# One measuring for two norms, and terms paired on Pool, in the second Mamba block of a four-layer network

## The edit

1. The two norms that follow each other are measured once. With v the variance of the stream, the first norm's root is (v+eps)^(-1/2) and that of both together is (v(1+eps)+eps^2)^(-1/2); Pool takes both powers in one operation on eight columns. ScalarE writes the rows twice, by either root; the singly normed ones are turned back by a new product ("s") and copied by ScalarE into the block's `src`.
2. Of every four terms the first two are added by Pool before TensorE adds them up: 12 identity products for 16 terms, all into bank 2 (before: banks 2 and 4 by turns).
3. The bank that this frees makes a third one for u*B, and TensorE may broadcast two terms ahead of the scan rather than one.
4. The product with silu(z), the addition of the norm of h and the addition into the stream go from VectorE to Pool.
5. The two silus of a chunk stand side by side in ScalarE's list.
6. The order is planned anew: chunks 44 units apart (46), terms 2.75 (2.85) from 46 on (60), the norms' stages spaced by 1.6 (1.3), the four first feed-forward products 3.2 apart (1.5), the stage 4 units later and the following feed-forward 128 units after the last chunk's begin (134).

```diff
+    flat_once = main[:, 6, :]
...
-            eng.tensor_scalar(rstd[:, k, 0, :], means[:, k, :, 1], EPS, None, ALU.add).then_inc(s.norm_veps)
+            z = eng.tensor_scalar(rstd[:, k, 0, 0:TPC], means[:, k, :, 1], EPS, None, ALU.add)
+            if m.twin:
+                z = eng.tensor_scalar(rstd[:, k, 0, TPC:2 * TPC], means[:, k, :, 1], 1.0 + EPS, EPS * EPS, ALU.mult, ALU.add)
+            z.then_inc(s.norm_veps)
...
+            w = 2 * TPC if m.twin else TPC
+            eng.tensor_tensor(rstd[:, k, 1, 0:w], rstd[:, k, 0, 0:w], minus_half[:, 0:w], ALU.pow).then_inc(s.norm_pow)
...
+            if m.twin:
+                eng.wait_ge(*m.twin())
+                for t in range(TPC):
+                    sl = slice(t * TILE, (t + 1) * TILE)
+                    eng.activation(flat_once[:, sl], psum[:, b, sl], ACT.Copy, scale=rstd[:, k, 1, t:t + 1])
...
-    MB_US, STATE_US, STATES_AT, PACE = 46.0, 2.85, 60.0, 1.3
+    MB_US, STATE_US, STATES_AT, PACE = 44.0, 2.75, 46.0, 1.6
...
-    T_MB = m2_at[-1] - 28.0
+    T_MB = m2_at[-1] - 24.0
...
-        return psum[:, 7 if q % 2 else 3, :]
+        return psum[:, (3, 7, 4)[q % 3], :]
...
-        norms.append(Norm(t0, ("s", i), lambda c=c: chunk(c), x_ready[c], None, lambda i=i: src_of(i),
-                          (lambda i=i: mb_dve(i - LANES, "x")) if i >= LANES else (lambda: ma_dve(7, "x")), None, None, PACE, True))
-        norms.append(Norm(t0 + 14.0, ("h", i), lambda i=i: src_of(i), lambda i=i: normed(("s", i)), None, None, None,
-                          col("n1g"), col("n1b"), PACE, True))
...
+        norms.append(Norm(t0, ("h", i), lambda c=c: chunk(c), x_ready[c], None, None, None, col("n1g"), col("n1b"), PACE, True,
+                          (lambda i=i: mb_pe(i - 1, "s")) if i else (lambda: (s.m1_z2, 128))))
...
+                if name == "s":
+                    eng.wait_ge(*norm_scaled(norm_no["h", i]))
+                    for t in range(TPC):
+                        sl = slice(t * TILE, (t + 1) * TILE)
+                        z = eng.transpose(bank[:, sl], flat_once[:, sl], ident)
...
+            eng.activation(src_of(i), misc_bank(i, "s"), ACT.Copy).then_inc(sem)
...
+    def pool_mb(eng, chunks):
+        for i in chunks:
+            c, src, xc = ACROSS[i], src_of(i), xc_of(i)
+            yield mb_at[i] + 97.0
+            eng.wait_ge(*mb_dve(i, "yd"))
+            eng.tensor_tensor(xc, xc, sz_of(i), ALU.mult).then_inc(s.mb_yz)
+            yield mb_at[i] + 120.0
+            eng.wait_ge(*normed(("m", i)))
+            eng.tensor_tensor(src, src, xn(("m", i)), ALU.add).then_inc(s.mb_addm)
+            yield mb_at[i] + 180.0
+            eng.wait_ge(*mb_dve(i, "fb"))
+            eng.tensor_tensor(chunk(c), chunk(c), src, ALU.add).then_inc(s.mb_x)
+
+    def term_no(q):
+
+        return 12 * (q // NS) + 3 * (q % NS // 4) + (1, 1, 2, 3)[q % 4]
...
     def pe_state_zb(eng):
-        for q, i, n, when in state_items(-1.6):
+        for q, i, n, when in state_items(-3.2):
...
+            elif q == 2:
+                eng.wait_ge(s.m2_done, 8)
             else:
-                eng.wait_ge(s.st_h, q - 1)
+                eng.wait_ge(s.st_h, q - 2)
...
-            eng.tensor_tensor(cc_of(q), cc_of(q), da_of(q), ALU.mult).then_inc(s.st_y)
+            y = eng.tensor_tensor(cc_of(q), cc_of(q), da_of(q), ALU.mult)
+            if q % 4 >= 2:
+                y.then_inc(s.st_y)
+            else:
+                y.then_inc(s.st_half)
+            if q % 4 == 1:
+                eng.wait_ge(s.st_half, 2 * (q // 4 + 1))
+                eng.tensor_tensor(cc_of(q), cc_of(q), cc_of(q - 1), ALU.add).then_inc(s.st_y)
...
+            if q % 4 == 0:
+                continue
...
-            eng.matmul(acc_of(i), ident, cc_of(q), start=n == 0, stop=n == NS - 1).then_inc(s.st_acc)
+            eng.wait_ge(s.st_y, term_no(q))
+            eng.matmul(psum[:, 2, :], ident, cc_of(q), start=n == 1, stop=n == NS - 1).then_inc(s.st_acc)
...
-    plan_moe2(mb_at[-1] + 134.0)
+    plan_moe2(mb_at[-1] + 128.0)
```

More of the change, by code:

```diff
@@ L83 @@
 lane_dve0 lane_dve1 lane_dve2 lane_dve3 lane_dve4
-st_da st_zb st_db st_h st_keep st_y st_acc
+st_da st_zb st_db st_h st_keep st_half st_y st_acc mb_yz mb_addm mb_x
 st_c_out st_c_in0 st_c_in1 st_c_in2 st_c_in3 st_c_in4 st_c_in5 st_c_in6
@@ L87 @@
 Sems = namedtuple("Sems", SEMS)
-Norm = namedtuple("Norm", "at key src ready pair dst free gain bias pace centred", defaults=(1.0, False))
+Norm = namedtuple("Norm", "at key src ready pair dst free gain bias pace centred twin", defaults=(1.0, False, None))
 def weave(programs):
@@ L156, in build @@
     routerr = at("router_w_r", [P, 2 * NRW], F32R)
-    minus_half = at("minus_half", [P, TPC], F32)
+    minus_half = at("minus_half", [P, 2 * TPC], F32)
     euler = at("euler", [P, TPC], F32)
@@ L167, in build @@
     means = at("norm_means", [P, 2, TPC, 2], F32)
-    rstd = at("norm_rstd", [P, 2, 2, TPC], F32)
+    rstd = at("norm_rstd", [P, 2, 2, 2 * TPC], F32)
     w0n = at("attn0_weights", [P, N0_COLS], F32)
@@ L1988, in m2_acc @@
         if cc == 8:
-            return 4, mb_dve(7, "yd")
+            return 4, (s.st_h, NS * NC_)
         if cc == 12:
@@ L2019, in build @@
     LANES = 5
-    MB_US, STATE_US, STATES_AT, PACE = 46.0, 2.85, 60.0, 1.3
+    MB_US, STATE_US, STATES_AT, PACE = 44.0, 2.75, 46.0, 1.6
     NS = 16
-    T_MB = m2_at[-1] - 28.0
+    T_MB = m2_at[-1] - 24.0
     mb_at = [T_MB + MB_US * i for i in range(NC_)]
-    MB_PE = numbered("x z d bc dt out f0 f1 f2 f3 g fe")
-    MB_ACT = numbered("tail cv silu sz d cr b0 abs m b1 exp ln b2 oc h0 h1 h2 h3")
-    MB_DVE = numbered("conv r0 r1 dl u yd yz addm addf fb x")
+    MB_PE = numbered("s x z d bc dt out f0 f1 f2 f3 g fe")
+    MB_ACT = numbered("sc tail cv silu sz d cr b0 abs m b1 exp ln b2 oc h0 h1 h2 h3")
+    MB_DVE = numbered("conv r0 r1 dl u yd addf fb")
     def lane_base(lane, names):
@@ L2070, in cc_of @@
         return wa_t[:, 23 + k, :] if k < 5 else nat_t[:, k - 5, :]
-    def acc_of(i):
-        return psum[:, 4 if i % 2 else 2, :]
     c_rows, folded = wa_t[64:96, 16, :], w1n[:, 1024:1024 + P]
     def zb_of(q):
-        return psum[:, 7 if q % 2 else 3, :]
+        return psum[:, (3, 7, 4)[q % 3], :]
     def hid_of(o):
         return wa_t[:, 28 + o, :]
-    MISC = (("x", 30.0, "dve", "conv"), ("z", 31.5, "act", "sz"), ("d", 39.0, "act", "d"), ("bc", 42.5, "dve", "r0"),
-            ("dt", 44.5, "act", "m"), ("out", 114.8, "act", "oc"), ("f0", 162.0, "act", "h0"), ("f1", 163.5, "act", "h1"),
-            ("f2", 165.0, "act", "h2"), ("f3", 166.5, "act", "h3"), ("g", 169.0, "dve", "addf"), ("fe", 193.5, "dve", "fb"))
+    MISC = (("s", 12.0, "act", "sc"), ("x", 16.0, "dve", "conv"), ("z", 17.5, "act", "sz"), ("d", 25.0, "act", "d"),
+            ("bc", 28.5, "dve", "r0"), ("dt", 30.5, "act", "m"), ("out", 99.7, "act", "oc"), ("f0", 139.0, "act", "h0"),
+            ("f1", 142.2, "act", "h1"), ("f2", 145.4, "act", "h2"), ("f3", 148.6, "act", "h3"), ("g", 151.5, "dve", "addf"),
+            ("fe", 176.5, "dve", "fb"))
     misc = []
@@ L2100, in build @@
         t0 = mb_at[i]
-        norms.append(Norm(t0, ("s", i), lambda c=c: chunk(c), x_ready[c], None, lambda i=i: src_of(i),
-                          (lambda i=i: mb_dve(i - LANES, "x")) if i >= LANES else (lambda: ma_dve(7, "x")), None, None, PACE, True))
-        norms.append(Norm(t0 + 14.0, ("h", i), lambda i=i: src_of(i), lambda i=i: normed(("s", i)), None, None, None,
-                          col("n1g"), col("n1b"), PACE, True))
-        xn_uses.append((t0 + 14.0, ("h", i), lambda i=i: mb_pe(i, "z")))
-        norms.append(Norm(t0 + 122.5, ("m", i), lambda i=i: sz_of(i), lambda i=i: mb_act(i, "oc"), None, None, None,
+        norms.append(Norm(t0, ("h", i), lambda c=c: chunk(c), x_ready[c], None, None, None, col("n1g"), col("n1b"), PACE, True,
+                          (lambda i=i: mb_pe(i - 1, "s")) if i else (lambda: (s.m1_z2, 128))))
+        xn_uses.append((t0, ("h", i), lambda i=i: mb_pe(i, "z")))
+        norms.append(Norm(t0 + 106.0, ("m", i), lambda i=i: sz_of(i), lambda i=i: mb_act(i, "oc"), None, None, None,
                           col("mg"), col("mb"), PACE, True))
-        xn_uses.append((t0 + 122.5, ("m", i), lambda i=i: mb_dve(i, "addm")))
-        norms.append(Norm(t0 + 147.0, ("f", i), lambda i=i: src_of(i), lambda i=i: mb_dve(i, "addm"), None, None, None,
+        xn_uses.append((t0 + 106.0, ("m", i), lambda i=i: (s.mb_addm, i + 1)))
+        norms.append(Norm(t0 + 124.0, ("f", i), lambda i=i: src_of(i), lambda i=i: (s.mb_addm, i + 1), None, None, None,
                           col("n2g"), col("n2b"), PACE, True))
-        xn_uses.append((t0 + 147.0, ("f", i), lambda i=i: mb_pe(i, "g")))
-        norms.append(Norm(t0 + 180.0, ("e", i), lambda i=i: src_of(i), lambda i=i: mb_dve(i, "addf"), None, None, None,
+        xn_uses.append((t0 + 124.0, ("f", i), lambda i=i: mb_pe(i, "g")))
```

(85 more changed lines are left out.)

16 lines of the change are left out of this document (5 added, 11 removed).

## The program it belongs to

```python
x = x + 0.5 * _L2_ffn_ref(_layernorm(x, axis=-1), ...)
x = x + _L2_attn_ref(_layernorm(x, axis=-1), ...)          # the block of the change
x = x + 0.5 * _L2_ffn_ref(_layernorm(x, axis=-1), ...)
...
def _ln(x, g, b, eps=1e-05):
    m = x.mean(-1, keepdims=True)
    v = ((x - m) ** 2).mean(-1, keepdims=True)
    return (x - m) / jnp.sqrt(v + eps) * g + b
def _mamba(x, ...):                                        # 128 channels, 16 states
    x_in, z = jnp.split(x @ in_proj_w.T, 2, axis=-1)
    x_prev = jnp.pad(x_in, ((0, 0), (1, 0), (0, 0)))[:, :L]
    x_c = jax.nn.silu(x_prev * conv_w[:, 0] + x_in * conv_w[:, 1] + conv_b)
    dt, Bm, Cm = jnp.split(x_c @ x_proj_w.T, [DT_RANK, DT_RANK + N_STATE], axis=-1)
    delta = jax.nn.softplus(dt @ dt_proj_w.T + dt_proj_b)
    deltaA = jnp.exp(delta[..., None] * -jnp.exp(A_log))
    dBu = delta[..., None] * Bm[:, :, None, :] * x_c[..., None]
    # per step t: h = deltaA_t * h + dBu_t ;  y_t = sum over 16 states of h * C_t
    y = (y + x_c * Dp) * jax.nn.silu(z)
    return y @ out_proj_w.T
h = _mamba(_ln(src, n1_g, n1_b), ...)
src = src + _ln(h, mnorm_g, mnorm_b)
f = _ln(src, n2_g, n2_b) @ ffn_w1.T                        # 512 wide
src = src + jnp.where(f >= 0, f, 0.01 * f) @ ffn_w2.T
src = src + (_ln(src, n3_g, n3_b) @ fe_w.T + fe_b)
```

## Baseline

| what | value |
|---|---|
| profiled execution's own time | 3429.97 us |
| span of its trace | 3427.6 us |
| TensorE matmuls busy | 3057.7 us (89%) |
| VectorE busy | 2440.2 us (71%) |
| ScalarE busy | 2004.3 us (58%) |
| Pool busy | 673.2 us (20%) |
| first and last term of the second Mamba | 1860.5 us (VectorE's first product), 2254.4 us (Pool's last) |
| an identity product of the sum (two passes, L2359) | 1.02 us |
| a table load of ScalarE | 1.28 us |

### Its profile

The page is one execution under the profiler, slowest core; times in us unless marked ns, Lnnn a source line. Parts: engine busy times, 40 slices in busy tenths (PEclk is TensorE's granted clock), DMA queues, the critical chain, the costliest instruction groups (busy, mean ns, idle before and its releaser), DMA issues. The chain is left out here.

```text
span 3427.6 us, 45401 instructions
## 1 busy us (share of the span) xinstructions
PE 3057.7 (89%) x15166; PEld 1915.3 (56%) x15166; DVE 2440.2 (71%) x5443; ACT 2004.3 (58%) x3406; POOL 673.2 (20%) x547
## 2 busy tenths in 40 slices
PE   7998899898999998789988888788899998799998
PEld 5766334333777663246554334345577776677776
DVE  5566777774554777778766888876777777677776
ACT  4442666666444455444445777634477776377776
POOL 1020110100000000000002554520133332033332
PEclk9999999999999999889999999999999998799999
DMA  2001121211100330012333222223310110001111
GB/s 87 1 19 29 54 59 62 73 55 34 37 1 1 110 99 14 0 47 97 101 116 109 87 84 83 82 69 119 122 47 29 50 43 11 19 29 50 41 35 53
DMA packets 117871, 193.45 MB, mean 56 GB/s; under 512 B 18396, under 2 KB 31132, under 8 KB 117512
## 3 DMA queue, kind: packets, MB, share of 16 engines
q1 hardware_dynamic: 116056, 187.68, 17.7%
q10 hardware_dynamic: 1584, 2.88, 0.2%
HBM read 172.23 MB, written 18.25 MB: 56 GB/s over the span
## 5 line engine op out<-in xcount | busy, mean ns | idle before, releaser
L412 POOL TENSOR_TENSOR norm_rstd<-norm_rstd,minus_half 128x4 f32<-128x4 f32 x144 | 180.1, 1251 | 1538.3 <-DVE norm_rstd L403 1537.3
L2460 ACT ACTIVATE main_tiles_r<-banks,feature_cols 128x512 fp32r<-128x512 f32 x512 | 352.8, 689 | 188.6 <-PE banks L263 166.6
L2468 DVE TENSOR_TENSOR main_tiles_r<-main_tiles,main_tiles_r 128x512 fp32r<-128x512 f32 x512 | 382.8, 763 | 68.2 <-ACT main_tiles L2461 66.7
L973 DVE TENSOR_REDUCE gate_scratch<-banks 128x2 f32<-128x1024 f32 (+2 forms) x320 | 345.4, 1113 | 98.4 <-PE banks L252 52.7
L1131 ACT ACTIVATE main_tiles<-banks 128x512 f32<-128x512 f32 (+1 forms) x608 | 317.4, 578 | 154.2 <-PE banks L1117 54.6
L261 PE MATMUL banks<-normed_pairs,moe_weights 128*128 128x512 f32 x740 | 368.1, 497 | 9.2 <-ACT main_tiles L2461 6.5
L2461 ACT ACTIVATE main_tiles<-banks,feature_cols 128x512 f32<-128x512 f32 x512 | 350.0, 684 | 0.0
L261 PE MATMUL banks<-main_tiles_r,moe_weights 128*128 128x512 f32 x700 | 308.0, 440 | 31.5 <-DVE main_tiles_r L2468 26.7
L2505 POOL TENSOR_TENSOR normed<-normed,main_tiles 128x512 f32<-128x512 f32 x128 | 217.6, 1700 | 532.8 <-DVE main_tiles L2494 532.8
L262 PE MATMUL banks<-normed_pairs,moe_weights 128*128 128x512 f32 x740 | 291.4, 394 | 0.0
L263 PE MATMUL banks<-normed_pairs,moe_weights 128*128 128x512 f32 x740 | 291.4, 394 | 0.0
(11 more groups left out here) (370 smaller groups left out, 6834.7 us busy)
## 6 DMA issues: line engine op xcount, KB each, us to landing
main_tiles<-gates_d SPq DMA_DIRECT2D x400, 256.0 KB, 3.3
mamba_tiles<-c_rows_d SPq DMA_DIRECT2D x92, 256.0 KB, 3.2
spare_nat<-c_rows_d SPq DMA_DIRECT2D x36, 256.0 KB, 3.2
found_d<-main_tiles SPq DMA_DIRECT2D x32, 256.0 KB, 2.0
parts_d<-bf_parts SPq DMA_DIRECT2D x48, 128.0 KB, 1.8
q_stacks<-parts_d SPq DMA_DIRECT2D x192, 32.0 KB
k_stacks<-parts_d SPq DMA_DIRECT2D x192, 32.0 KB
weight_staging<-in_w SPq DMA_DIRECT2D x22, 256.0 KB, 3.8
```

The lines of the kernel that those rows point to most:

```text
L412: eng.tensor_tensor(rstd[:, k, 1, :], rstd[:, k, 0, :], minus_half[:, :], ALU.pow).then_inc(s.norm_pow)
L973: eng.tensor_reduce(o.rearrange("p (n s) -> p s n", s=2)[:, :, j0:j0 + per], psum[:, b0:b0 + 2, 0:per * (k1 - k0)].rearrange("p s (n c) -> ...
L2460: eng.activation(pair_3(j)[0], psum[:, 2 + j % 2, :], ACT.Relu, bias=bias)
L2468: eng.tensor_tensor(lo, h3_of(j), hi.bitcast(F32), ALU.subtract).then_inc(s.m3_lo)
```

## Timing with the edit

About level: a run takes 0.35% less time than it did.

| kernel | median us | ratio to before (95% interval) |
|---|---|---|
| before | 3427.09 (3424.75 to 3432.73, 6 runs) | 1 |
| after | 3415.14 (3414.29 to 3418.95, 6 runs) | 0.9965 (0.9955 to 0.9975) |

The kernel became faster by 12 us. Forecast were 3392 us, with a range of 3374 to 3412 us.

The account below looks back on a forecast made before the run. VectorE's work and waits were taken to pace the second Mamba; its period falls from 52.65 to about 47.5 us, 7.5 periods of 5.1 us saving 38 us. Start (3 gained) and tail (3 lost) offset: 3392 us, range 3374 to 3412.

Parts of the forecast that it names:

- That VectorE's work sets the period: Second Mamba: VectorE's work, 45.8 us a chunk, and its 6.8 us of waiting were claimed to set the 52.65 us period.
- Waits forecast to fall by 1 us a chunk: VectorE's waits in the second Mamba: a third bank shrinks them, Pool gives some back; 1 us a chunk taken for all.
- forecast of 47.5: Period of one chunk in the second Mamba, claimed to become about 47.5 us, from 52.65 us.
- 4.2 us less work on VectorE: Per chunk, VectorE loses one norm's statistics, the gate product and two additions, gains one tiny operation: about 4.2 us less.
- Pool as the danger: Strongest counter-case: Pool's ordered queue, 36 us of work, makes VectorE wait 5 us more per chunk; kernel at 3440 us.
- The start and the tail: Starting the states earlier against the feed-forward before may bring 3 us; the last tail may lose 3.
- 38 us were forecast for the stage's work: Second Mamba's eight chunks, first and last only partly paced so: 7.5 periods of 5.1 us gained, 38 us.

## Looking back

### Why the prediction was wrong

**The main cause.** The kernel got only 12 us of some 40 because the new order puts two of a chunk's four first feed-forward products behind the output product of the next chunk. With these products planned 1.5 units apart again, all ahead of the output product, and everything else of the change kept, the kernel took 3384.8 us instead of 3415.1, its steady period 45.3 us in the mean instead of 50.8 (45.6 and 51.7 in the sixth). With them 1.5 apart but placed across the output product it took 3408.8 us, with 48.9 us a period. So the place costs most of it: 27 of 33 us by the ratios to the kernel before (0.9947 and 0.9965 against 0.9869), 19 of 28 us by the traces of the stage. The rest, which came with the wider spacing, is within the noise of the times.

**How it costs.** The output product is the latest thing of a chunk: it waits for the sum of all terms and for Pool's product. A feed-forward product behind it waits for it in TensorE's list, and for the bank that both use in turn until ScalarE has copied it out (0.96 us). Between the two stands the turn of the singly normed rows of a later chunk: TensorE makes it behind the output product, and ScalarE idles 3.49 us until it is there and copies it out first (1.20 us of idling with the four products ahead). What this turn costs by itself was not tried. ScalarE's next exp stands behind the relu of that product, and the scan of VectorE waits for the exp (2.62 us in each of two periods in a row; 0.81 us at the same place with the products ahead). It is not ScalarE's list alone: with only the exps planned one term earlier that wait was gone, others grew, and the kernel took 3412.5 us. The Trainium skill, page "PSUM — Partial Sum Buffer", section "Engine vs sequencer instructions", says that the queues of ScalarE, VectorE and GpSimd are strictly first in, first out, and that matmuls start in program order. The traces agree: the exp began at 2166.00 us, right after that relu, 7.1 us after the exp before it.

**That VectorE's work sets the period: wrong.** This was the step that failed. VectorE was the busiest engine (45.1 of 52.7 us), and the prediction took it for the limit, so that work taken from it would shorten the period by as much. In the kernel after, giving it back three operations, 2.2 us of work a period, left the kernel at 3410.8 us, where work as the limit would have made it 3435; its mean period was 50.0 us, not longer than 50.8. In the variant with the products ahead it left the period unchanged (45.5 us), though VectorE was then nearly full. Busiest is not the same as full: before, VectorE waited 6.6 us a period for others, and such waits grow or shrink as the order of the lists decides. The Trainium skill, page "Perfetto Trace Analysis", sections "Identifying the Most-Contended Engine" and "Optimization Strategy", says to optimize the engine of highest occupancy first, and then to find its gaps and what blocks there. Here 2.9 us less on the busiest engine came with a period only 1 us shorter, and the second half, following the 2.62 us gap back, led to the spacing and its 6.1 us.

**Waits forecast to fall by 1 us a chunk: the sign was wrong.** They rose from 6.6 to 8.2 us, which makes this the term that was missed by most: 2.6 of the 4.2 us by which the period shown missed its forecast of 47.5. The prediction priced Pool's load and the third bank and gave no price at all to the spacing of the feed-forward products, although the planned times told that they would fall on both sides of the output product (142.2, then 143.7 for the output of the next chunk, then 145.4). With the spacing undone the waits were 2.6 us, 4 us less than before.

**4.2 us less work on VectorE: 2.9 us.** The operations went as counted, but one that stayed, the addition that completes delta (two inputs in SBUF), took 1.43 us instead of 0.67, as it now starts just behind an operation of Pool's; and the small operations on the variances took 1.19 us in the period where they had taken 0.89, though there was one norm less.

**Pool as the danger: mostly not.** Its load came out as forecast (33.8 us a period, forecast 36), and it does delay the output product. But with the pair sums taken from Pool the kernel took 3420.3 us, no less than after, and with Pool fully as busy as in the kernel after, the variant with the four products ahead of the output product ran in 45.6 us a period. So Pool's lateness costs mainly where other work stands behind the output product. Whether it has a part in the 45.6 us that are left was not tested.

**The start and the tail.** An earlier start was to bring 3 us. The first scan came 148.5 us after the first addition of the feed-forward pass ahead in the trace before and 149.2 us after, so nothing was gained. The tail lost 4.8 us, where 3 were forecast. The last chunk, with few others in flight, brought 7.1 us.

**What of the forecast holds.** 38 us were forecast for the stage's work. The change without its spacing took 3384.8 us, 44 us less than the kernel before run beside it (3429.1 us), so a gain of that size was there to be had. It is split otherwise than forecast: 3.3 us less work and 4.0 us less waiting a period, not 4.2 and 1. TensorE's mean clock does not explain the difference between the variants: 0.90 in a period of 51.7 us and 0.89 in one of 45.6 us. At the critical place it differs: in the sixth period the output product took 1.94 us in the kernel after and 1.10 with the products ahead. But it took 1.10 us too in the fifth period of the kernel after, which lasted 50.4 us, and in the sixth of the kernel with only the exps planned earlier, which lasted 50.9 us. So this is not the main part.

### What to carry to other kernels

When each engine runs a fixed list, ask of every piece that is moved in it what it now stands behind: a piece of short work must not come behind the latest product of another chunk, neither in the list nor in a ring of banks. If an engine is busiest but still waits a good part of a period, as here 6.6 of 52.7 us, price the waits by the order of the lists, not by its work. A change of several parts wants the replanned times tried by themselves; here one spacing, of the products and of their relus, took back most of what all the rest had brought (33 of 44 us).

### What the runs showed of the hardware that was not expected

An addition on VectorE with both inputs in SBUF (128x512, f32) took 0.67 us in the median before and 1.43 us after (the eight additions of delta). Pool was at work beside it in both kernels; what changed is which of the two started first. A place of the kernel before, then one of the kernel after:

```profile
2099.60 0.67 DVE L2245 TENSOR_TENSOR mamba_tiles<-mamba_tiles 128x512 f32<-128x512 f32 x1
2099.83 1.57 POOL L2346 TENSOR_TENSOR mamba_tiles<-mamba_tiles 128x512 f32<-128x512 f32 x1 [2.75 <-DVE mamba_tiles L2319]
...
2144.89 1.27 POOL L2382 TENSOR_TENSOR mamba_tiles<-mamba_tiles 128x512 f32<-128x512 f32 x1
2145.28 1.43 DVE L2264 TENSOR_TENSOR mamba_tiles<-mamba_tiles 128x512 f32<-128x512 f32 x1
```

Before, VectorE's addition started first and kept its 0.67 us, and Pool's product took 1.57 us instead of 1.27. After, Pool's pair sum is first and keeps its 1.27 us, and the addition takes 1.43 us and ends at 2146.71, 0.55 us behind it. The Trainium skill, page "SBUF — State Buffer", section "Summary: rules for kernel authors", says that when a VectorE operation has two SBUF inputs and the GpSimd operation reads SBUF, the second to issue blocks fully until the first has finished. The traces agree with that: the later one pays, and VectorE's time is what is left of Pool's operation plus most of its own. The same holds for one of the operations that were moved: the addition of the norm took 1.46 us on VectorE before, behind an operation of Pool's, and 0.68 us in the last chunk, where Pool was idle. So the change took one such collision off VectorE and put another in its place.

TensorE's granted clock fell where the engine had paused. In the kernel after (columns as in the windows above):

```profile
2136.50:2141.50 5.00, 2.07 (x5) 0.49 (x4) 4.81 (x14) 4.94 (x10) 3.49 (x3) 1.00 0.46 153
2141.50:2146.50 5.00, 2.12 (x7) 1.24 (x8) 4.88 (x5) 4.29 (x7) 2.87 (x3) 0.55 0.12 39
```

After 5 us with 2.07 us of matmuls the mean clock of the next 5 us is 0.55 of the full one, so most of that stretch was at the lower of the two levels, 1.2 GHz and not 2.4. Later in the period the identity products of one term, 1.02 us at full clock, took 2.03 us. Over the stage the kernel with less work on TensorE had the lower clock, 0.90 against 0.95 in a period, so part of the work taken off TensorE came back as slower work: four pairs of identity products of 1.02 us and the centring of one norm (1.06 us) went, 5.1 us at full clock, and a busy time of 3.5 us less was left of it.
